# A transformer block on one core: the row maximum of the second score pair taken in two reductions, one per PSUM bank

**Profile.** The page is one execution under the profiler, slowest core; times in us unless marked ns, Lnnn a source line. Parts: engine busy times, 40 slices in busy tenths (PEclk is TensorE's granted clock), DMA queues, the critical chain, the costliest instruction groups (busy, mean ns, idle before and its releaser), DMA issues. The chain is left out here.

```text
span 1470.8 us, 20160 instructions
## 1 busy us (share of the span) xinstructions
PE 1317.0 (90%) x6514; PEld 1020.0 (69%) x6514; DVE 1046.6 (71%) x2025; ACT 949.6 (65%) x1439; POOL 961.8 (65%) x556
## 2 busy tenths in 40 slices
PE   5889789898989989998989999899989899997998
PEld 4667667676767767676767767676767677665987
DVE  7777658587776868686867768686867778577863
ACT  2777657576776757576766767576767677563442
POOL 4484948668594949587684949496775958440543
PEclk9999989999999999999999999999999999998999
DMA  2462434435252525344352534344443525531000
GB/s 97 93 147 43 115 65 96 102 79 119 57 111 57 111 58 114 82 93 104 78 115 43 121 61 107 64 104 93 93 104 64 106 59 115 165 65 44 23 22 30
DMA packets 32211, 125.67 MB, mean 85 GB/s; under 512 B 3344, under 2 KB 15504, under 8 KB 19728
## 3 DMA queue, kind: packets, MB, share of 16 engines
q0 software_dynamic: 14656, 101.72, 33.7%
q1 hardware_dynamic: 17488, 23.21, 4.9%
HBM read 21.11 MB, written 6.29 MB: 19 GB/s over the span
## 5 line engine op out<-in xcount | busy, mean ns | idle before, releaser
L978 DVE TENSOR_REDUCE qmax<-ps_s 128x1 f32<-128x1024 f32 x512 | 625.9, 1223 | 347.3 <-PE ps_s L516 327.7
L803 ACT ACTIVATE probs<-ps_s,negmax 128x1024 f32<-128x1024 f32 x512 | 566.4, 1114 | 390.9 <-DVE negmax L982 320.7
L516 PE MATMUL ps_s<-k_hi,q_hi 128*128 128x512 f32 x1024 | 426.4, 416 | 114.1 <-ACT probs L803 109.3
L430 POOL TENSOR_TENSOR pool_sum<-probs,pool_sum 128x2048 f32<-128x2048 f32 x93 | 454.9, 4891 | 0.0
L516 PE MATMUL ps_s<-k_hi,q_lo 128*128 128x512 f32 x1024 | 405.3, 396 | 0.0
L516 PE MATMUL ps_s<-k_lo,q_hi 128*128 128x512 f32 x1024 | 405.2, 396 | 0.0
L516 PEld LDWEIGHTS ps_s<-k_hi,q_hi 128*128 128x128 f32 x1024 | 194.5, 190 | 236.2 <-ACT probs L803 138.0
L439 POOL TENSOR_SCALAR probs<-probs,rinv 128x2048 f32<-128x2048 f32 x93 | 193.1, 2077 | 120.1 <-DVE rinv L989 119.5
L516 PEld LDWEIGHTS ps_s<-k_hi,q_lo 128*128 128x128 f32 x1024 | 195.2, 191 | 43.7
L516 PEld LDWEIGHTS ps_s<-k_lo,q_hi 128*128 128x128 f32 x1024 | 195.5, 191 | 32.3
L812 ACT ACTIVATE probs<-probs,rinv 128x2048 f32<-128x2048 f32 x93 | 186.9, 2009 | 0.0
(11 more groups left out here) (131 smaller groups left out, 1868.3 us busy)
## 6 DMA issues: line engine op xcount, KB each, us to landing
dma_sum<-probs POOLq DMA_DIRECT2D x93, 1024.0 KB, 7.0
wqk_raw<-in_w_qk SPq DMA_DIRECT2D x16, 256.0 KB, 2.6
w_quantised<-quantised POOLq DMA_DIRECT2D x14, 256.0 KB, 2.7
ffn_raw<-in_w SPq DMA_DIRECT2D x9, 256.0 KB, 3.3
acc<-in_x SPq DMA_DIRECT2D x4, 512.0 KB, 6.0
wv_raw<-in_w_v SPq DMA_DIRECT2D x16, 128.0 KB, 2.0
wo_raw<-in_w_o SPq DMA_DIRECT2D x16, 128.0 KB, 2.0
x_stage<-in_x SPq DMA_DIRECT2D x4, 512.0 KB, 4.2
```

Source lines behind the costliest of these rows:

```text
L430: pool.tensor_tensor(pool_sum[:, :], probs[:, buf[u], :], pool_sum[:, :], ALU.add).then_inc(pool_added, 1)
L516: ins = pe.matmul(ps, a, b, start=first and i == 0, stop=last and i == n - 1)
L803: act.activation(probs[:, b, j * PAIR:(j + 1) * PAIR], score_pair(r, j), ACT.Exp, bias=negmax[:, r % 2:r % 2 + 1], scale=1.0, accum_out=ro ...
L978: dve.tensor_reduce(qmax[:, r % 2, j:j + 1], score_pair(r, j), AX_X, ALU.max).then_inc(qmax_done, 1)
```

**Timings so far.**

| what | value |
|---|---|
| time, median of 3 runs | 1471.55 us (1471.11 to 1472.43) |
| the profiled execution: time / span | 1472.49 us / 1470.8 us |
| TensorE busy | 1317.0 us, 90% |
| VectorE busy | 1046.6 us, 71%; of it L978 625.9 us in 512 instructions |
| ScalarE busy | 949.6 us, 65% |
| GpSimd busy | 961.8 us, 65% |
| VectorE idle before L978, ended by the scores | 327.7 us |
| ScalarE idle before L803, ended by the negated maximum | 320.7 us |
| TensorE idle before the first score matmul of a bank, ended by an exponential | 109.3 us |
| GpSimd idle before L439 into probs, ended by the inverted sum | 119.5 us in 93 instructions |
| mean granted TensorE clock | 0.976 of full speed |

**Computes.**

```python
x = L0_attn_x                                     # (1, 2048, 256)
# attention: 16 heads of 128; note that keys are summed over queries ("bhqk,bhkd->bhkd")
qkv = jnp.einsum('bsh,hf->bsf', layernorm(x), w_qkv)
scores = jnp.einsum('bhqd,bhkd->bhqk', q, k) / sqrt(128)
probs = softmax(scores, axis=-1)
values = jnp.einsum('bhqk,bhkd->bhkd', probs, v)  # column sums of probs times v
x = x + layernorm(values_in_token_order @ w_o)
# feed-forward: weights made ternary by their mean magnitude, gelu between them
x = x + layernorm(gelu(layernorm(x) @ w1q.T + b1) @ w2q.T + b2)
```

**Patch.** The second pair's reduction over 1024 columns becomes two over 512 columns, each with its own place in `qmax`. TensorE signals each bank of the second pair when its three matmuls are done, and the first pair as before when its six are. The maximum over `qmax` reads three values in place of two. The counts in the waits follow.

```diff
-        qmax = sb("qmax", [P, 2, 2])
+        qmax = sb("qmax", [P, 2, 3])
...
-            sp.wait_ge(s_ready, 2 * UNITS * LAST)
+            sp.wait_ge(s_ready, 3 * UNITS * LAST)
...
                     ins = product(ps_s[:, 2 * ring_pair(r, j) + bank, :],
                                   [(q_hi[:, q, qs], q_lo[:, q, qs], k_hi[:, par, ks], k_lo[:, par, ks])])
-                ins.then_inc(s_ready, 1)
+                    if j or bank:
+                        ins.then_inc(s_ready, 1)
...
-            def pair_max(n, r, j):
-                dve.wait_ge(s_ready, 2 * n + j + 1)
-                dve.tensor_reduce(qmax[:, r % 2, j:j + 1], score_pair(r, j), AX_X, ALU.max).then_inc(qmax_done, 1)
+            def first_max(n, r):
+                dve.wait_ge(s_ready, 3 * n + 1)
+                dve.tensor_reduce(qmax[:, r % 2, 0:1], score_pair(r, 0), AX_X, ALU.max).then_inc(qmax_done, 1)
+
+            def second_max(n, r, bank):
+                dve.wait_ge(s_ready, 3 * n + 2 + bank)
+                dve.tensor_reduce(qmax[:, r % 2, 1 + bank:2 + bank], score_pair(r, 1)[:, bank * BANK:(bank + 1) * BANK],
+                                  AX_X, ALU.max).then_inc(qmax_done, 1)
 
             def row_max(n, r):
-                dve.wait_ge(qmax_done, 2 * n + 2)
+                dve.wait_ge(qmax_done, 3 * n + 3)
...
-                pair_max(n, r, 0)
-                pair_max(n, r, 1)
+                first_max(n, r)
+                second_max(n, r, 0)
+                second_max(n, r, 1)
```

**After the run.** Change in run time: +0.19%.

| | before | after |
|---|---|---|
| median, 20 runs each | 1471.88 us (1468.09 to 1474.01) | 1474.62 us (1472.03 to 1476.41) |
| ratio, 95% interval | | 1.0019 (1.0012 to 1.0026) |
| profiled execution, time / span | 1472.49 / 1470.8 us | 1474.62 / 1472.9 us |
| mean granted TensorE clock | 0.976 | 0.962 |

A forecast was written before the change was run, and what follows sets the result against it. The prediction took GpSimd to set the pace in most heads, so the stretch up to unit 3's inverse counts. 4.6 us from 14 heads plus 1 to 3 us from first and last gave 6.5 us: 1465.0 us, between 1460.5 and 1470.0.

The forecast's parts named there:

- GpSimd sets the pace in most heads, from unit 3's inverse to an exponential late in the head: Most heads: GpSimd's chain starts at unit 3's inverted sum, never waits for VectorE; a late exponential waits 4.4 us.
- Maxima that come sooner between those two points only lengthen that wait: Between unit 3's inverse and the late exponential: sooner maxima gain nothing; the stretch to the next unit 3 counts.
- In slot 3 the maximum comes 0.15 us sooner, by slot 4 it is 0.33 us: VectorE: slot 3's second pair ends at about 705.34, not 705.49; slot 4's at about 709.57, not 709.90.
- This gives 14 x 0.33 = 4.6 us: Unit 3's inverse comes 0.33 us sooner in each of 14 heads, 4.6 us in sum.
- The first and last heads gain 1 to 3 us, since TensorE's stalls shrink: First and last heads, not waiting for GpSimd this way: TensorE's shorter stalls give 1 to 3 us together.
- The other side: VectorE's chain 0.15 us longer per slot, unit 3's inverse 0.15 us later in 14 heads: 1474.5 us; slower, chance 0.06.

**Why the prediction was wrong.**

The main cause of the outcome is TensorE's clock. (A head is done in 16 slots, 0 to 15, one for each 128 queries; a unit is what a slot makes.) The change makes the maxima of slots 5 to 15 come sooner, TensorE gets further ahead of GpSimd, and its wait for slot 15's exponential, late in the head, grows from about 3.2 to about 4.5 us. The granted clock is then 0.5, the lower level of 1.2 GHz, for 6.8 us in each of the eleven like heads from the fourth to the fourteenth, where before it was so for 0 to 3.4 us in ten of them and for 6.8 in one. Over the eleven heads that is 75 us with the change and 27 before it. That low clock lies on the stretch that sets the head's length. With TensorE's wait filled by matmuls of no use, the clock stayed at full in these heads, and the same change took 1453.7 us in place of 1474.6; the kernel before took 1459.1 in place of 1471.9. In the eleven heads the low clock cost 18.3 us with the change and 9.6 without it, and heads that had run at full clock anyway were no shorter for the filling (80.65 and 80.68 us). It is not one trace's chance: the mean granted clock was 0.958 to 0.963 in all 20 executions of the change, and 0.974 to 0.977 in the 17 of the kernel before that ran beside the experiments. The Trainium skill, "TensorE: Matmul & The Clock Gate", Part 1, says that the array's clock is either half or full and that recent activity decides which; the traces agree: in all six of them the granted clock is 0.50 or 1.00 at every moment, and with the wait filled it stays at 1.00 in the eleven heads.

Point by point:

- *GpSimd sets the pace in most heads, from unit 3's inverse to an exponential late in the head.* Right. That exponential waits for GpSimd in 14 heads before and after, 61.2 and 75.2 us in all.
- *Maxima that come sooner between those two points only lengthen that wait.* This is the step that failed. They lengthened it, and the longer wait was not free: the low clock behind it cost 8.7 us more in the eleven heads than before. With the halved reductions in slots 5 to 15 alone the kernel took 1475.9 us, 0.29% more than before; with them in slots 0 to 4 alone it took 1461.4 us, 0.7% less.
- *In slot 3 the maximum comes 0.15 us sooner, by slot 4 it is 0.33 us.* Right but for some hundredths: 0.17 and 0.31 us in the trace. A half took 683 ns, and 690 were assumed.
- *This gives 14 x 0.33 = 4.6 us.* Only for some of the heads. With the wait filled, the six of the eleven that don't end with the loop's jump became 0.2 to 0.4 us shorter (one from 79.76 to 79.44 us), but the five that end where the loop jumps back became up to 0.45 us longer (80.64 to 81.09), and the eleven heads gained 0.4 us in sum. At that jump VectorE started its halves 1.2 us late, with its input ready and 1.9 us after a packet of the instruction queue; that it waited for instructions is likely and not shown.
- *The first and last heads gain 1 to 3 us, since TensorE's stalls shrink.* Too small. Up to the fourth head the change gained 4.4 us, from the fifteenth on 1.8 us, 6.2 together. It made up for most of the 8.3 us lost in between. Part of it may be the clock's as well: behind the fifteenth mark the time at half clock was 14 us with the change and 20 before it.
- *The other side: neighbouring reductions hide nothing of each other, and VectorE's longer chain costs time: 1474.5 us.* The number came out nearly so, by luck, and the reason not. Two halves that follow each other took 1.28 us, not 2 x 0.683 = 1.37, and with the halves on the critical slots alone the kernel was faster.

With the wait filled in both kernels the change is worth 1459.1 less 1453.7 = 5.4 us. That lies near the 6.5 us that the prediction reckoned for it, but by luck, for it is made up otherwise: of the 7.1 us between the two profiled spans 0.4 come from the eleven heads, where most of the forecast gain was to be, and 6.7 from the heads before and behind. The chance given to a slower kernel was 0.06, and nowhere in it was the clock asked about, though the kernel before already showed waits of about 3.2 us, and behind some of them matmuls that followed each other at 0.43 us in place of 0.23.

**What to carry to other kernels.**

Time gained on an engine that must then wait is not always merely lost: if the engine is TensorE, read how long it waits already and what the granted clock is in the stretch behind the wait, which here set the length of the head. Here two ways out were measured. Apply the speed-up to the slots that lie between the last wait for the slower engine and the start of its next chain, and leave the others as they are: 1461.4 us, 10.5 less than the kernel before. Or keep it everywhere and fill the wait with matmuls of no use: 1453.7 us, 18.2 less than the kernel before and 20.9 less than the change; the filling alone, without the change, brought 12.8. When a forecast says "this only lengthens a wait", name the engine that waits and what its being idle changes.

**What the runs showed of the hardware that had not been expected.**

- A wait of TensorE of 3.1 to 3.4 us was followed by half clock in some heads and not in others: among the eleven heads before, four had none, six had 3.4 us of it and one, with a wait of 4.1 us, had 6.8 us. Waits of 3.9 to 5.2 us gave 6.8 us in all 22 heads of the two kernels that have them (the change, and its halves in slots 5 to 15 alone). In the run with the halves in slots 0 to 4 a wait of 3.9 us gave only 3.4 us, so the length of the wait alone doesn't decide it. What does was not tried.
- After a loop's jump VectorE took up its work late: in the kernel before 4.0 us after its last work, although the scores had been ready for more than 4 us, and in the change with the wait filled a second time, by 1.2 us. The trace puts this down to "issue", that is, to nothing that it shows, or to scores long since ready. In all six traces, at 30 of 30 jumps, VectorE's first maximum started 1.92 to 1.97 us after an 8 KB packet of the instruction queue had started. That VectorE waits there for its instructions fits this and wasn't tried.
